# Position-bias remainder moved out of its own matmul into spare contraction rows of the transposed scores

**Profiler page.** The page is one execution under the profiler, slowest core; times in us unless marked ns, Lnnn a source line. Parts: engine busy times, 40 slices in busy tenths (PEclk is TensorE's granted clock), DMA queues, the critical chain, the costliest instruction groups (busy, mean ns, idle before and its releaser), DMA issues. The chain is left out here.

```text
span 995.2 us, 45261 instructions
## 1 busy us (share of the span) xinstructions
PE 936.7 (94%) x16004; PEld 752.9 (76%) x16004; DVE 890.6 (89%) x2003; ACT 763.5 (77%) x1736; POOL 780.4 (78%) x981
## 2 busy tenths in 40 slices
PE   2699999999999999999999999999998689999998
PEld 0378888888888888888888888888887456666665
DVE  6778999999999999999999999999987589999997
ACT  2488888888888888888888888888886545555554
POOL 6278888888888888888888888888886777777771
PEclk9999999999999999999999999999999789999999
DMA  6122322222222222222222222222222145555555
GB/s 203 34 73 72 82 74 74 67 69 75 77 74 73 67 70 74 77 74 73 67 71 75 76 74 72 67 72 79 75 64 54 23 82 114 118 118 118 113 116 107
DMA packets 140117, 80.61 MB, mean 81 GB/s; under 512 B 106035, under 2 KB 139092, under 8 KB 140070
## 3 DMA queue, kind: packets, MB, share of 16 engines
q1 hardware_dynamic: 139750, 79.91, 32.7%
q10 hardware_dynamic: 320, 0.07, 0.0%
HBM read 10.48 MB, written 9.63 MB: 20 GB/s over the span
## 5 line engine op out<-in xcount | busy, mean ns | idle before, releaser
L474 POOL TENSOR_TENSOR pl<-p 113x294 f16<-113x294 f32 x512 | 347.8, 691 | 54.2 <-ACT p L567 43.2
L910 DVE TENSOR_REDUCE rowmax<-banks 113x12 f32<-113x588 f32 x256 | 192.6, 752 | 45.5 <-PE banks L721 45.4
L738 PE MATMUL banks<-Qh,KAg 128*128 128x147 f16 x2048 | 218.2, 228 | 0.0
L567 ACT ACTIVATE p<-banks 113x294 f32<-113x294 f32 x512 | 207.2, 418 | 11.9 <-PE banks L738 8.3
L738 PEld LDWEIGHTS banks<-Qh,KAg 128*128 128x128 f16 x2048 | 166.7, 97 | 31.4
L754 PE MATMUL banks<-Vb,p 113*128 113x36 f16 x3072 | 183.8, 180 | 0.7 <-POOL pl L474 0.7
L754 PE MATMUL banks<-Vb,pl 113*128 113x36 f16 x1536 | 169.3, 180 | 0.0
L754 PEld LDWEIGHTS banks<-Vb,p 113*128 113x128 bf16 x3072 | 162.0, 97 | 1.0 <-POOL pl L474 0.9
L707 PE MATMUL banks<-bs_h,idt 113*128 113x294 f16 x512 | 146.6, 293 | 13.8 <-DVE mT L936 3.4
L1148 ACT ACTIVATE gel<-banks 128x448 f32<-128x448 f32 (+1 forms) x192 | 90.6, 510 | 83.9 <-PE banks L1179 83.7
L707 PE MATMUL banks<-bt_h,idt 113*128 113x294 f16 x512 | 148.6, 290 | 3.1 <-DMA Qh<-mT 2.6
(11 more groups left out here) (148 smaller groups left out, 2685.5 us busy)
## 6 DMA issues: line engine op xcount, KB each, us to landing
Qh<-QAB SPq DMA_DIRECT2D x192, 98.0 KB, 2.2
Vb<-Vn SPq DMA_DIRECT2D x256, 54.0 KB, 2.0
xres<-in_x SPq DMA_DIRECT2D x64, 147.0 KB, 2.2
KAh<-KA SPq DMA_DIRECT2D x192, 49.0 KB, 1.9
out_y<-ybuf SPq DMA_DIRECT2D x64, 147.0 KB, 2.1
Qh<-KAh SPq DMA_DIRECT2D x4, 588.0 KB, 6.2
Qh<-mT SPq DMA_DIRECT2D x128, 4.6 KB, 2.2
Vb<-KAh SPq DMA_DIRECT2D x2, 432.0 KB, 6.3
```

The lines of the kernel that those rows point to most:

```text
L474: nc.gpsimd.tensor_tensor(pl[p % 4][:, :, :, 0:N].rearrange("p a w n -> p (a w) n"), p32[p % 4][:, :, :, 0:N].rearrange("p a w n -> p (a w ...
L567: nc.scalar.activation(p32[p % 4][:, :, :, 0:N].rearrange("p a w n -> p w a n"), src, ACT.Exp, scale=1.0 / SB).then_inc(s_exp, 1)
L738: i = nc.tensor.matmul(bank[:, w * COLS:(w + 1) * COLS], KAg[upar][:, 2 * p + w, :, :].rearrange("p g n -> p (g n)"), Qh[upar][:, level, : ...
L910: nc.vector.tensor_reduce(rowmax[:, 2 * p:2 * p + 4, :].rearrange("p (k w) a -> p k (w a)", k=2), sc[0:AP_, :, 0:2 * COLS].rearrange("p k ...
```

**Timings so far.**

| | before |
|---|---|
| time, median of 3 | 996.65 us |
| time of the profiled execution | 996.99 us |
| its span in the profile | 995.2 us |
| TensorE busy | 936.7 us (94%) |
| VectorE busy | 890.6 us (89%) |
| ScalarE busy | 763.5 us (77%) |
| GpSimd busy | 780.4 us (78%) |
| DMA | 80.61 MB in 140117 packets |

**Computes.**

```python
xw  = windows(roll(layernorm(x)))                        # 1024 windows, 49 tokens, 48 channels
q, k, v = split(xw @ qkv_w + qkv_b)                      # 6 heads of 8
attn = einsum('bhnd,bhmd->bhnm', q * SCALE, k)
attn = attn + rpb[None]                                  # position bias, one 49x49 table per head
attn = attn.reshape(B, NW, NH, N, N) + MASK[None, :, None]   # 0 or -100, by the window's place
out  = einsum('bhnm,bhmd->bnhd', softmax(attn), v) @ proj_w + proj_b
x1   = x + roll_back(out)
y    = x1 + gelu(layernorm(x1) @ fc1_w + fc1_b) @ fc2_w + fc2_b
```

**Patch.** The matmul with `bt_l` is left out of `t_scores`. Its table is instead laid out, once, as rows of the moving operand `Qh` that held zeros (48 rows of the low level, 30 spare rows of the low level, 20 spare rows of the high level), and the matching columns of the identity stand in the same rows of the stationary operand. As the two levels now need different stationary operands, there is a second K block `KB` beside `KAg`. Its rows 0 to 47 are copied from `KAg` by one transfer per unit; the rest is constant. `KB` lies where the MLP's transposed inputs lie later (and the raw weights earlier), and the expanded bias rows are built in parts of the residual buffer that are loaded late. The rows are changed once more for the last strip of the image. The diff, with the declarations of names and semaphores cut:

```diff
@@ constants
+KROWS = TROW + G
+BLR = HP * UW * N
+PLACES = ((slice(LOW, ROWS), 1, slice(0, LOW)), (slice(KROWS, FULL), 1, slice(GP, GP + FULL - KROWS)),
+          (slice(KROWS, KROWS + 16), 0, slice(GP + FULL - KROWS, GP + FULL - KROWS + 16)),
+          (slice(KROWS + 16, KROWS + 19), 0, slice(GP + FULL - KROWS + 16, AP_)),
+          (slice(KROWS + 19, KROWS + 20), 0, slice(LOW, LOW + 1)))
@@ buffers
+        KB = [hT_flat[:, i * UW * FULL:(i + 1) * UW * FULL].rearrange("p (w g n) -> p w g n", g=G, n=GP) for i in range(2)]
+        low_rows = [xres_all[:, UNITS - 8 + 4 * i:UNITS - 4 + 4 * i, :].rearrange("p u c -> p (u c)").bitcast(f16)[:, 0:BLR]
+                    .rearrange("p (a w n) -> p a w n", a=HP, n=N) for i in range(2)]
+        strip_rows = nc.dram_tensor("strip_rows", (AP_, BLR), f16, kind="Internal").ap()
@@ SyncE
                     flat = k[:, :, :, :, :].rearrange("p l w g n -> p (l w g n)")
                     sp.dma_start(flat, zeros[:, 0:8 * PAIRS * HP * CP]).then_inc(s_zero, 16)
 
+            def place_in_q(par, rows):
+                for hp in range(HP):
+                    sp.dma_start(QAB[par][LOW + hp:ROWS:HP, 1, :, :].rearrange("p w n -> p (w n)"),
+                                 rows[hp:LOW:HP, hp * UW * N:(hp + 1) * UW * N]).then_inc(s_rows, 16)
+
+            def place_in_blocks(par, rows):
+                for dst, level, src in PLACES:
+                    sp.dma_start(Qh[par][dst, level, :, :, :].rearrange("p a w n -> p (a w n)"), rows[src, :]).then_inc(s_rows, 16)
+
+            PLACED = 16 * (HP + len(PLACES))
+
+            def place_identity():
+                for par in range(2):
+                    for dst, level, src in PLACES:
+                        k = (KAg, KB)[level][par]
+                        n = dst.stop - dst.start
+                        sp.dma_start(k[dst, :, :, :].rearrange("p w g n -> p w (g n)"),
+                                     idt[src, :].unsqueeze(1).to_broadcast([n, UW, FULL])).then_inc(s_ident, 16)
+                    sp.dma_start(KB[par][TROW:KROWS, :, :, :].rearrange("p w g n -> p (w g n)"),
+                                 KAg[0][TROW:KROWS, :, :, :].rearrange("p w g n -> p (w g n)")).then_inc(s_ident, 16)
+
+            def second_block(u, par):
+                sp.wait_ge(s_kg[1], done(u))
+                sp.dma_start(KB[par][0:LOW, :, :, :].rearrange("p w g n -> p (w g n)"),
+                             KAg[par][0:LOW, :, :, :].rearrange("p w g n -> p (w g n)")).then_inc(s_kb[par], 16)
+
             def step(t, par, late):
                 new = 1 - par
                 if isinstance(t, int) and t == 0:
                     sp.wait_ge(s_zero, NZERO)
+                    sp.wait_ge(s_expanded, 1)
+                    early = low_rows[0].rearrange("p a w n -> p (a w n)")
+                    for k in range(2):
+                        place_in_q(k, early)
+                        place_in_blocks(k, early)
                 if exists(t - 1):
                     sp.wait_ge(s_mT, done(t - 1))
                     for g in range(G):
@@ -441,20 +490,41 @@
                         sp.wait_ge(s_qlow, 2 * done(t))
                         sp.wait_ge(s_vlow, done(t))
                     wait(sp, s_st, PAIRS * done(t - 2))
+                    if isinstance(t, int) and t == 0:
+                        sp.wait_ge(s_rows, 2 * PLACED)
+                    if isinstance(t, int) and EDGE <= t < EDGE + 2:
+                        place_in_blocks(par, strip_rows)
+                        sp.wait_ge(s_rows, (3 + t - EDGE) * PLACED)
                     for hp in range(HP):
                         sp.dma_start(Qh[par][hp:ROWS:HP, :, hp, :, :], QAB[par][hp:ROWS:HP, :, :, :]).then_inc(s_tb[par], 16)
+                    if not (isinstance(t, int) and t == 0):
+                        second_block(t, par)
                     wait(sp, s_pv, PAIRS * done(t - 2))
                     for w in range(2):
                         for g in range(G):
                             sp.dma_start(Vb[par][g * GP:(g + 1) * GP, :, w, g, :],
                                          Vn[par][w * GP:(w + 1) * GP, :, g, :, :].rearrange("p l a d -> p l (a d)"))\
                               .then_inc(s_vb[par], 16)
+                if isinstance(t, int) and t == 0:
+                    sp.wait_ge(s_kz, 1)
+                    sp.wait_ge(s_prep, 2)
+                    sp.wait_ge(s_kg[1], 1)
+                    place_identity()
+                    second_block(t, par)
+                if isinstance(t, int) and t == 4:
+                    sp.wait_ge(s_expanded, 2)
+                    sp.dma_start(strip_rows, low_rows[1].rearrange("p a w n -> p (a w n)")).then_inc(s_saved, 16)
+                if isinstance(t, int) and EDGE - 1 <= t < EDGE + 1:
+                    sp.wait_ge(s_saved, 16)
+                    sp.wait_ge(s_tb[new], blocks_of(t - 1, new))
+                    place_in_q(new, strip_rows)
                 if exists(t + 5) and not late:
                     load(t + 5, new)
                 if isinstance(t, int) and t == EDGE + 1:
                     load(t + 6, par)
                 if isinstance(t, int) and UNITS + 2 <= t < UNITS + 2 + FRONT:
                     u = t - UNITS - 2
+                    sp.wait_ge(s_st, PAIRS * UNITS)
                     sp.wait_ge(s_mlo, done(u))
                     mlp_transpose(sp, u)
             attention_phase(sp, step, clear_blocks, None)
@@ -595,8 +665,8 @@
                 if exists(t):
                     wait(act, s_st, PAIRS * done(t - 2))
                     act.wait_ge(s_klow, 2 * done(t))
-                    nc.scalar.activation(KAg[par][:, :, 0, 0:N], KA[par][:, :, :], ACT.Copy,
-                                         scale=grow[:, 0:1]).then_inc(s_kg[0], 1)
+                    nc.scalar.activation(KAg[par][0:KROWS, :, 0, 0:N], KA[par][0:KROWS, :, :], ACT.Copy,
+                                         scale=grow[0:KROWS, 0:1]).then_inc(s_kg[0], 1)
                 if exists(t + 1):
                     q_high(0)
                 if exists(t + 3):
@@ -604,8 +674,8 @@
                 if exists(t - 1):
                     exp(t - 1, 0)
                 if exists(t):
-                    nc.scalar.activation(KAg[par][:, :, 1, 0:N], KA[par][:, :, :], ACT.Copy,
-                                         scale=grow[:, 1:2]).then_inc(s_kg[1], 1)
+                    nc.scalar.activation(KAg[par][0:KROWS, :, 1, 0:N], KA[par][0:KROWS, :, :], ACT.Copy,
+                                         scale=grow[0:KROWS, 1:2]).then_inc(s_kg[1], 1)
                 if exists(t + 2):
                     ln_high(act, t + 3)
                 if exists(t - 1):
@@ -730,13 +800,15 @@
                         for g in range(G):
                             pe.wait_ge(s_kg[g], done(u))
                         pe.wait_ge(s_mrow, 16 * G * done(u))
+                        pe.wait_ge(s_kb[upar], 8 * (u - upar) + 16)
+                        if isinstance(u, int) and u == 0:
+                            pe.wait_ge(s_ident, 2 * 16 * (len(PLACES) + 1))
                     wait(pe, s_exp, PAIRS * u + p - 1)
                     bias_pair(bank, bt_h, wrapped(u, late), p, True)
-                    bias_pair(bank, bt_l, wrapped(u, late), p, False)
                     for w in range(2):
                         for level in range(2):
                             i = nc.tensor.matmul(bank[:, w * COLS:(w + 1) * COLS],
-                                                 KAg[upar][:, 2 * p + w, :, :].rearrange("p g n -> p (g n)"),
+                                                 (KAg, KB)[level][upar][:, 2 * p + w, :, :].rearrange("p g n -> p (g n)"),
                                                  Qh[upar][:, level, :, 2 * p + w, :], start=False, stop=True, skip_group_check=True)
                     i.then_inc(s_st, 1)
 
@@ -842,7 +914,8 @@
                 dve.wait_ge(s_link, chain[0])
 
             for k in (*QAg, *KAg):
-                nc.vector.memset(k[:, :, :, :], 0.0)
+                i = nc.vector.memset(k[:, :, :, :], 0.0)
+            i.then_inc(s_kz, 1)
 
             def clear_tokens():
                 for k in xT:
@@ -868,6 +941,16 @@
                 for k in p32:
                     nc.vector.memset(k[:, :, :, N:GP], 1.0)
 
+            def expand_low(strip, part):
+                rows = low_rows[strip].rearrange("p a (i w) n -> p a i w n", i=2)
+                if part < HP:
+                    return nc.vector.tensor_copy(rows[:, part, :, 0:NWX - 1, :],
+                                                 bt_l[:, 2 * strip, part * N:(part + 1) * N].unsqueeze(1).unsqueeze(1)
+                                                 .to_broadcast([AP_, 2, NWX - 1, N]))
+                return nc.vector.tensor_copy(rows[:, :, :, NWX - 1, :],
+                                             bt_l[:, 2 * strip + 1, :].rearrange("p (a n) -> p a n", n=N).unsqueeze(2)
```

(29 more changed lines are left out.)

**Estimate beforehand.** The prediction took TensorE as the engine with least slack, with VectorE capping the gain. From 996.65 us it took 37 us for shorter steps and added 14 us of single costs: about 974 us, range 959 to 990 us.

**After the run.** Slower: a run takes 4.1% more time than it did.

The changed kernel takes 1038.08 us, the median of 4 runs (1036.48 to 1041.61); the kernel before, timed beside it, 997.0 us. The ratio is 1.041, 95% interval [1.0389, 1.043]: slower by 4%, where 974 us was forecast.

A forecast was written before the change was run, and what follows sets the result against it.

The forecast's parts named there:

- The gain of 37 us: Steady attention steps: dropping eight low-table matmuls frees 1.04 us of TensorE; 0.6 us per step taken, over some 61 steps.
- VectorE's share: Attention steps: VectorE, busy 0.92 of the time, about 10.7 us of a step, limits the gain to 0.9 us per step.
- 14 us for single costs: Outside the steady steps: about 9 us of waiting after late constant rows plus about 5 us for other items.
- 9 us for start-up: Start-up: constant KB rows placed after 43.9 us, twelve transfers and K's copy delay the first transposed scores and row maxima.
- 5 us for the rest: Earlier placing of rows, the expansion on VectorE and the two steps before the last strip add about 5 us.
- The rival named in the prediction: Transfer queue: one more 0.6 us issue per step delays maxima's rows; steps stay 11.6 us, about 1008 us; slower: chance 0.06.

**Why the prediction was wrong.**

**The gain of 37 us was read from TensorE's busy time, and that time was not what set the step.** The argument ran: TensorE is busy for 197.70 of 200 us, a step loses 1.04 us of its matmuls, VectorE leaves 0.9 us of room, so take 0.6 us. The duration of the matmuls was right; that they lie on the path was not. With the eight matmuls left out of the kernel before and nothing added, a steady step went from 11.46 to 11.40 us and the time from 998.34 to 990.83 us (ratio 0.9926 [0.9909, 0.9942]). In the changed kernel a step takes 11.41 us. So of 1.04 us some 0.06 us came back, and the rest became waiting of TensorE. A matmul's row lasts 0.29 us while the next starts 0.13 us later; rows that overlap hide gaps, and a share of 99% made of them is not 99% of TensorE's peak. The start times give an estimate of the room: with each matmul counted at the usual distance to the next (0.125 us for 294 columns, 0.17 us for 392, 0.064 us for 147, 0.025 us for 36, and so on), the same 200 us hold about 188 us of matmuls in the kernel before, some 0.7 us free in each step, and about 172 us with the low table's matmuls left out.

**VectorE's share was no bound either.** The prediction capped the gain by VectorE's 10.7 us of an 11.6 us step, taking what was left as winnable. (The 11.6 us came from a single step; over 40 steps it is 11.46 us.) With a reduction of 0.48 us replaced by an instruction of 0.25 us nothing changed (ratio 0.9995 [0.9977, 1.0013]), nor did leaving out ScalarE's squaring besides (0.9996), nor all of it together with the low matmuls left out (991.45 us, where the matmuls alone gave 990.83 us). Each cut on VectorE or ScalarE came back as a wait of 0.3 to 0.4 us shortly behind it.

**What holds the step.** The traces show a ring over four engines in which each hands over to the next with next to no slack. In the kernel before: ScalarE from the second masked K piece (404.34 us) to the exponential of the next unit's first pair (ends 406.96); GpSimd's low part of it and its centring (407.04 to 408.43); VectorE's low part of the tokens, which ends 0.36 us after that centring, and its work up to the residual (ends 412.45); TensorE's K projection, transposes and one score pair, and VectorE's first row maxima (from 413.88); TensorE's next scores and second K projection, and then the next masked K piece at 415.86 us, one step later. Some of its rows:

```profile
404.34 0.59 ACT L542 ACTIVATE KM<-banks,lorow 128x392 f16<-128x392 f32 x1
...
406.54 0.42 ACT L567 ACTIVATE p<-banks 113x294 f32<-113x294 f32 x1
...
411.95 0.50 DVE L1000 SCALAR_TENSOR_TENSOR xres<-banks,xres 112x336 f32 x1
...
413.66 0.21 ACT L296 ACTIVATE var<-sqsum 112x7 f32<-112x7 f32 x1 [0.82 <-DVE sqsum L291]
...
413.88 0.77 DVE L910 TENSOR_REDUCE rowmax<-banks 113x12 f32<-113x588 f32 x1 [0.32 <-PE banks L721]
...
415.24 0.33 PE L655 MATMUL banks<-xT,wh 97*128 97x392 f16 x1
...
415.86 0.59 ACT L542 ACTIVATE KM<-banks,lorow 128x392 f16<-128x392 f32 x1
```

No transposed-score matmul is a link of it. At two places two branches of nearly equal length run side by side, which fits that single cuts won nothing. From the exponential to VectorE's low part one branch goes through GpSimd's centring, the other through ScalarE's second K block and high part (ends 408.17, and VectorE starts at 408.20). Putting the high part 0.85 us earlier on ScalarE shortened only the second, and VectorE's instruction stretched from 0.59 to 0.97 us until 0.36 us after the centring. From the residual to the masked K piece one branch goes through TensorE and the row maxima, the other through VectorE's sum of squares and ScalarE, which waits 0.82 us for it and is then busy without a gap from 413.66 to 415.86 us, the squaring among its work. Leaving the squaring out (0.48 us) gave a wait of 0.40 us for TensorE's K projection: this branch had been longer by only about 0.1 us. VectorE's reduction lies on neither.

The seven runs that cut or swapped work within a step agree with this ring, but it is read from the traces. No run shortened both branches or a link that they share, so the ring is not shown as the cause. Shown is only that leaving out TensorE's low matmuls, VectorE's reduction and ScalarE's squaring, or changing that order on ScalarE, in the combinations tried, wins at most 0.06 us a step. The 0.06 us that the matmuls were worth may come from ScalarE's part of the ring, which takes 2.10 us instead of 2.20 us from the K piece to the start of the exponential without them (401.61 to 403.71; 404.34 to 406.54); that is argued.

**The main cause of the slowdown was missing from the sum: one store.** The changed kernel's span is 39.5 us longer than that of the kernel before, and 20.2 us of this are lost at unit 5. The prediction put 14 us for single costs, 9 us for start-up and 5 us for the rest, and did not count the store of the last strip's bias rows at all. It has 113 rows of 4,704 bytes and ran on one of 16 DMA engines (DMA share 0.06, 26 GB/s); the row maxima of unit 4, issued behind it, landed about 20 us late, and all engines came to a stand behind TensorE's wait of 19.54 us. With the same bytes in a store of 112 rows and one of 1 row the time fell from 1038.08 to 1018.65 us. The Trainium skill ("DMA: Bandwidth & Descriptors", section "Why a DMA increments its semaphore by 16 and not by 1") says that a transfer is given the largest number of engines, at most 16, that divides the size of the slowest dimension (leaving out those of size 1) of both its sides. By that rule 113, a prime, gets one engine and 112 sixteen, and the trace agrees: 0.06 against 0.72 of the DMA engines' time. The kernel before had its own 113-row tables cut into 112 and 1 (the initial loads of `rpb` and the mask); that was a hint.

**The single costs.** Start-up was forecast as 9 us and is 9.3 us: the constant rows of the K blocks hold SyncE's queue from 44.01 to 53.70 us while the row maxima of unit 0 stand ready from 43.97 us on, and these are issued only at 54.94 us; TensorE waits 8.92 us for them. For the right reason, then. The last strip was put with smaller items at 5 us and is 11.7 us: with store and placing left out the time fell by a further 12.3 us, to 1006.31 us. This term was too small because three units in a row lose 4.2, 4.1 and 3.4 us (31.2 less 27.0 and so on): eight transfers and a wait for their landing stand ahead of Q's blocks and of the maxima. And 2.5 of the 11.7 us stay when nothing is placed: there the copy of K, V's blocks and two loads stand ahead of unit 57's maxima, which are issued 3.0 us after they are ready, against 1.2 us in the kernel before.

**The rival named in the prediction, and the sum.** The rival was that one more issue per step would delay the maxima's rows, for 1008 us. It had the step's time right, nearly unchanged, but not for its reason, so that was luck: the queue stands idle from 408.71 to 411.06 us in a step of the changed kernel, and the step is 0.01 us longer than without any of the copies. Only at unit 57, where a second load is issued as well, does the fuller queue delay the maxima. What the sum should have been: 996.65, less 2 to 4 for the steps, plus 9.3, 20.2 and 11.7, gives 1034 to 1036 us; measured were 1038.08 us, and the spans put another 1.5 us behind unit 63 (39.5 less 38.0), whose cause stays open. Of the 64 us between forecast and measurement some 34 are the gain that did not come, and 27 the single costs.

**What to carry to other kernels.**

A busy share near 100% on one engine, and 92% on another, does not make either the bound, and a cut that wins nothing may only mean that a second branch is as long: before pricing a change by an engine's time, leave the work out and time that, or follow who waits for whom around one whole step and see whether the removed instruction is a link. Single transfers outside the loop deserve the same look as those inside: count the rows of each new transfer, and cut it so that the bulk has a number of rows that spreads, and look at what is queued behind it. Constants that are laid out once are not free if the queue that lays them also carries a hand-over of the loop.

**What the runs showed of the hardware.**

- One 519.1 KB store of 113 rows ran at 26 GB/s with a DMA share of 0.06; cut into 112 and 1 rows the stretch shows 0.72 and 200 GB/s. The load behind it in the same queue took 6.69 us to issue, against 0.42 us behind the cut store.
- VectorE's instruction with two SBUF inputs took 0.97 us when it started 0.14 us after GpSimd's centring, and 0.59 us when it started 0.52 us after it; both ended 0.36 us after the centring had ended. The Trainium skill ("SBUF — State Buffer", section "SBUF: two separate sides") has VectorE and GpSimd share a port pair as an exclusive lock, and names a VectorE operation with two SBUF inputs against a GpSimd operation that reads SBUF as such a case. The trace agrees as far as its times go; it does not show the port.
- During the 20 us in which TensorE stood still its granted clock fell from 1.00 to 0.50. Behind them the first matmul of 294 columns, at 124.37 us, took 0.42 us instead of 0.29 us; from 128 us on the clock read 1.00 and such a matmul took 0.29 us again.
